# Splitting C on 48 partitions and moving the small steps around two layer norms from GpSimd to VectorE, in a Mamba layer with mixture of experts

## The chip, the cores and the metric

The kernel runs on one core of a Trainium2 chip. The metric is device time in microseconds (us), from three runs of the kernel before. Beside it stands one profiled execution, whose trace gives every duration below. The engines are named as the profile names them: PE (TensorE), PEld (its weight loads), DVE (VectorE), ACT (ScalarE), POOL (GpSimd), SP (SyncE, which issues most DMAs here). SBUF and PSUM are the on-chip memories; matmuls write PSUM.

## What is computed

The input is x of 8 sequences, 512 steps, 128 channels. First a layer norm and a Mamba block, then a layer norm and a feed-forward of 16 experts with one expert for each token and 256 places in each. Cut to what matters (`rsqrt`, `softplus` and the clamps as in the reference; conv over 4 steps):

```python
a    = layernorm(x, 1e-5)
xn   = a * rsqrt(mean(a * a) + 1e-6) * norm_w
xb, gate = split(xn @ W_in.T)            # 256 inner channels each
xc   = silu(conv(xb) + conv_b)
dt   = soft_clamp(softplus(xc @ W_dt.T + b_dt), 0.001, 0.1)
Bp, Cp = xc @ W_B.T, xc @ W_C.T          # 16 states
def step(h, t):                          # h: [8, 256, 16]
    h = h * exp(soft_clamp(dt[t] * A)) + dt[t] * Bp[t] * xc[t]
    fac = minimum(20 / sqrt(sum(h * h)), 1)   # one number a sequence
    h = where(t % 10 == 0, h * fac, h)
    y = einsum('bdn,bn->bd', h, Cp[t]) + D * xc[t]
x1  = x + a + scale * ((y * silu(gate)) @ W_out.T)
out = x1 + top1_moe(layernorm(x1, 1e-5), Wg, w1, w2)
```

The state is rescaled by the norm of the whole state once in ten steps, so the scan falls into pieces of ten steps with a norm between them.

## The kernel before

**Segments and windows.** The 512 steps are 52 segments of ten (the last has two); six segments (s = 0 to 5) make a window of 60 steps, nine windows in all (w = 0 to 8). A tile of the scan has 128 channels on its partitions; its columns are 256 rows (two halves of the channels, 16 states, 8 sequences) of 11 places: the state that the segment starts from, and ten steps.

**One segment.** POOL makes dt x B x xc for both halves (`products`, L832, two instructions of 1280 columns), with B spread to all partitions by a DMA. ACT makes the decays (`decay`, L973, four parts into PSUM) from tanh rows it made before (`row_tanh`, L1083). DVE runs four scans (`scan`, L1357: 902, 506, 902 and 506 columns), each as soon as its decay stands. ACT squares the last states (L983), PE sums them (`norm_sum`, L1721), DVE reduces that to 8 numbers (`take_norm`, L1325), POOL raises them to the power -1/2 (`root`, L862), PE spreads the factor over the partitions (`norm_spread`, L1727), and DVE multiplies the last state by it (`restart`, L1331). That is the loop from segment to segment.

**C.** The scanned states are multiplied by C in place and then summed over the states by PE (`sum_y`, L1749). For states 8 to 15 POOL does the product (`c_last`, L846) with C spread by a DMA. For states 0 to 7 DVE does it (`c_mult`, L1408, in three pieces: states 0 to 3, 4 to 5, 6 to 7) with C in PSUM, where PE has spread it (`spread_c`, L1736): a matmul in bf16 of a matrix of ones with 24 rows, which are 8 states by 3 bf16 parts of the number, each on its own diagonal block and zero elsewhere. POOL makes the three parts by subtracting the upper half of a number twice (`split_c`, L857, two instructions on 16 partitions of 480 columns). SP then stores them into the diagonal of a zeroed DRAM array (`store_c`, L664, three DMAs at s = 4), from which each segment's 24 rows are loaded (`load_cd`, L677).

**Background of a window.** Projections, convolution, gates and the two layer norms of other windows are laid between these steps by hand; the order in each engine's program is the order of the calls in its loop over segments. The statistics of the input's norm (`ln_in`, L1255 to L1260) stand on DVE at s = 4, after the second piece of `c_mult`. From them POOL makes, in `ln_pool` (L789 to L797), for the first norm and for the norm over it: two sums of variance and epsilon, the negated mean, two powers, two biases and one scale, six instructions a window spread over s = 0, 1 and 2. ACT applies them (`norm_x`, `add_norm`). The second layer norm: `add_out` (L1420) at s = 2 and `out_stats` at s = 3 on DVE, `out_pool` (L866 to L871, four instructions) on POOL between the two halves of the products at s = 3, `make_h2` on ACT. `make_u` (L819) makes dt x xc for a window, on POOL.

**Start and end.** The first windows' preparation runs ahead of the loop; there `split_c(0)` stands on POOL ahead of the first `make_u`. After the last segment come the last norms (`out_pool`, `root_last`), routing, gathering of tokens, and the 16 experts.

Of the kernel before, what the change touches and what calls it, by code (L numbers as in the profile page):

```python
# [12 lines left out]
P = 128  # L13
# [9 lines left out]
LNK = 6  # L23
# [12 lines left out]
def mamba_moe(nc, x, norm_w, W_in, conv_w, conv_b, W_dt, b_dt, W_B, W_C, A_log, D_param, W_out,  # L36
# [36 lines left out]
    with ExitStack() as ctx:  # L73
# [37 lines left out]
        nmean2 = sb("nmean2", [P, TILES])  # L111
# [40 lines left out]
        cs = sb("cs", [NST, PARTS, SPW * BS])  # L152
        cdg = sb("cdg", [P, 2, CP0 * BS])
# [49 lines left out]
        ld_cd = [sem(f"ld_cd{r}") for r in range(2)]; st_cz = sem("st_cz"); st_cd = sem("st_cd")  # L203
# [410 lines left out]
        def _(sp):  # L614
# [23 lines left out]
            sp.wait_ge(const_dve, 5)  # L638
            for q in range(2):
                sp.dma_start(cdg_d[q].rearrange("s k n c -> (s k n c)").rearrange("(p c) -> p c", p=12 * B),  # L640
                             cdg[0:12 * B].rearrange("p q c -> p (q c)")[:, 0:SPW * PARTS * CP0 * CP0 * BS // (12 * B)]).then_inc(st_cz, 16)

# [9 lines left out]
            def store_c(v):  # L652
                sp.wait_ge(cs_ready, v + 1)
                sp.dma_start(c_d[v].rearrange("s n c -> n s c"),
                             cs[CP0:NST, 0].rearrange("p (s c) -> p s c", c=BS)).then_inc(st_c, 16)
                at_least(sp, cb_done, 2 * SPW * (v - 1))
                if v == 0:
                    sp.wait_ge(st_cz, 32)
                sp.wait_ge(cs_split, 2 * (v + 1))
                for part in range(PARTS):  # L660
                    d = cdg_d[v % 2]
                    d = bass.AP(tensor=d.tensor, offset=d.offset + part * CP0 * CP0 * BS,
                                ap=[[(CP0 + 1) * BS, CP0], [PARTS * CP0 * CP0 * BS, SPW], [1, BS]])
                    sp.dma_start(d, cs[0:CP0, part].rearrange("p (s c) -> p s c", c=BS)).then_inc(st_cd, 16)  # L664
# [1250 lines left out]
```

## Time and profile before

| | |
|---|---|
| median of three runs | 702.69 us (701.66 to 703.97) |
| the profiled execution | 703.21 us, of it 701.4 us span |
| PE busy | 614.2 us, 88% |
| POOL busy | 592.2 us, 84%, 411 instructions |
| DVE busy | 557.3 us, 79%, 892 instructions |
| ACT busy | 517.8 us, 74%, 1011 instructions |
| TensorE clock granted, mean | 0.963 |

The span is the time from the profile's first instruction to its last; the profiled execution's own time is 1.8 us longer. Busy shares are means over the whole span, in which the start (to about 50 us) and the tail of the experts (from about 550 us) differ from the loop in the middle; a window of the loop is read by itself.

### The profile page before, as it was taken

How to read it: one execution, taken by the hardware profiler on the slowest of the kernel's cores; microseconds unless marked ns; L12 is line 12 of the kernel's file. 1: busy time of each engine (PE TensorE's matmuls, PEld its weight loads, DVE VectorE, ACT ScalarE, POOL GpSimd, SP SyncE). 2: the span in 40 equal slices, each digit the busy share in tenths (PEclk: the TensorE clock that was granted, in tenths of full speed). 3: DMA queues.
4: the chain of work that ended last, by engine and by line, in shares of the span. 5: the costliest groups of instructions: out<-in, count | busy, mean ns of one | idle time of the engine just before them, and what ended most of it. 6: DMA issues, size and time to landing. Idle time of an engine off the chain costs nothing.

```text
span 701.4 us, 12866 instructions
## 1 busy us (share of the span) xinstructions
PE 614.2 (88%) x4108; PEld 477.9 (68%) x4108; DVE 557.3 (79%) x892; ACT 517.8 (74%) x1011; POOL 592.2 (84%) x411
## 2 busy tenths in 40 slices
PE   7589989989889998989999898999989893599774
PEld 6247676767767776767767676767767782589664
DVE  6558899999899999999999998989998985613221
ACT  3699989999989998998999899899978512112120
POOL 5279999999999999999999999998899961266775
PEclk9979999999999999999999999999999996689997
DMA  5241523245245423724542262334225305346540
GB/s 142 84 155 64 185 91 131 81 119 196 64 154 160 137 66 106 219 69 148 129 155 84 89 207 92 119 98 151 90 95 165 97 2 122 102 128 199 183 146 32
DMA packets 60753, 85.21 MB, mean 121 GB/s; under 512 B 14321, under 2 KB 40214, under 8 KB 60686
## 3 DMA queue, kind: packets, MB, share of 16 engines
q1 hardware_dynamic: 57176, 78.05, 36.1%
q0 software_dynamic: 2560, 6.08, 2.9%
q8 instruction: 33, 0.54, 0.3%
q10 hardware_dynamic: 950, 0.27, 0.2%
q14 instruction: 34, 0.28, 0.1%
HBM read 72.27 MB, written 12.32 MB: 121 GB/s over the span
## 4 chain that ended last, share of the span: by engine, by line
POOL 58%; issue 22%; PE 10%; DMA 4%; DVE 4%; POOLq 1%; ACTq 0%; SPq 0%; ACT 0%; DVEq 0%
POOL h L832 27%; POOL h L846 18%; POOL u L819 3%; PE ps L586 3%; PE ps L573 3%; POOL cs L857 2%; POOL fac L862 2%; DMA z<-rows_d,gidx 2%; POOL lnp L793 1%; POOL rstd L869 1%; PE ps L1633 1%; POOL out_dram L396 1%; PE ps L553 1%; DMA b0b<-b_d 1%; POOL z L388 1%
## 5 line engine op out<-in xcount | busy, mean ns | idle before, releaser
L1357 DVE TENSOR_TENSOR_SCAN h<-ps,h 128x902 f32<-128x902 f32 x204 | 320.0, 1608 | 22.6 <-ACT ps L973 14.5
L832 POOL TENSOR_TENSOR h<-u,scr 128x1280 f32<-128x1280 f32 x104 | 283.4, 2743 | 2.9
L1749 PEld LDWEIGHTS ps<-h,ident 128*128 128x128 f32 x1632 | 226.3, 191 | 21.6 <-issue 17.8
L1749 PE MATMUL ps<-h,ident 128*128 128x160 f32 x1632 | 232.7, 301 | 0.9 <-issue 0.5
L1083 ACT ACTIVATE z<-dtb,asc 128x240 f32<-128x240 f32 (+3 forms) x432 | 201.6, 537 | 0.1
L973 ACT ACTIVATE ps<-z 128x820 f32<-128x820 f32 (+1 forms) x208 | 137.7, 687 | 30.4 <-DVE h L1357 26.7
L846 POOL TENSOR_TENSOR h<-h,scr 128x1280 f32<-128x1280 f32 (+1 forms) x52 | 138.1, 2655 | 0.6 <-DVE h L1373 0.6
L1408 DVE TENSOR_TENSOR h<-h,ps 128x640 f32<-128x640 f32 (+1 forms) x155 | 87.7, 577 | 0.2
L1633 PE MATMUL ps<-xnT,wT 128*128 128x488 f32 x144 | 72.2, 613 | 0.0
L983 ACT ACTIVATE sqb<-h 128x208 f32<-128x208 f32 x102 | 45.0, 441 | 24.8 <-DVE h L1357 22.0
L388 POOL DMA_INDIRECT z<-rows_d,gidx x32 | 33.3, 1041 | 34.8 <-DVE gidx L494 25.3
L1721 PEld LDWEIGHTS ps<-sqb,sel 128*8 128x8 f32 x832 | 28.0, 90 | 45.4 <-ACT sqb L983 36.4
L1721 PE MATMUL ps<-sqb,sel 128*8 128x33 f32 x832 | 34.7, 194 | 27.2 <-ACT sqb L983 17.8
L422 ACT COPY h<-ps 128x256 f32<-128x256 f32 x16 | 6.0, 373 | 61.0 <-PE ps L561 61.0
L862 POOL TENSOR_TENSOR fac<-s,neghalf_e 8x1 f32<-8x1 f32 x52 | 27.5, 529 | 21.6 <-DVE s L1325 20.8
L1727 PEld LDWEIGHTS ps<-ident,fac 8*128 8x128 f32 x104 | 15.4, 184 | 42.6 <-POOL fac L862 42.5
L396 POOL DMA_INDIRECT out_dram<-z,sidx x32 | 31.9, 998 | 13.6 <-issue 7.7
L1331 DVE SCALAR_TENSOR_TENSOR h<-ps,h 128x256 f32<-128x256 f32 x52 | 32.0, 615 | 14.3 <-PE ps L1727 14.3
L511 DVE TENSOR_SCALAR h<-ps 128x512 f32<-128x512 f32 x16 | 11.1, 692 | 35.4 <-PE ps L573 35.4
L1633 PEld LDWEIGHTS ps<-xnT,wT 128*128 128x128 f32 x144 | 26.3, 198 | 15.5 <-issue 13.7
L1652 PE MATMUL ps<-xc,wT 128*128 128x488 f32 x72 | 34.3, 597 | 0.4 <-DVE xc L1314 0.4
L586 PEld LDWEIGHTS ps<-z,h 128*128 128x128 f32 x256 | 32.5, 200 | 0.7
(202 smaller groups left out, 811.7 us busy)
## 6 DMA issues: line engine op xcount, KB each, us to landing
scr<-b_d SPq DMA_DIRECT2D x52, 640.0 KB, 4.5
scr<-c_d SPq DMA_DIRECT2D x52, 320.0 KB, 4.7
z<-in_L_ffn_w_dram SPq DMA_DIRECT2D x32, 256.0 KB, 3.2
cdg<-cdg_d SPq DMA_DIRECT2D x52, 60.0 KB
xx_d<-xx SPq DMA_DIRECT2D x8, 256.0 KB, 2.0
xxr<-xx_d SPq DMA_DIRECT2D x8, 256.0 KB, 2.7
rows_d<-h2b SPq DMA_DIRECT2D x16, 120.0 KB, 2.1
rows_d<-xxr SPq DMA_DIRECT2D x16, 120.0 KB, 2.2
```

The costliest lines, as they stand in the source:

```text
L586: ins = pe.matmul(ps[:, 6 + q, t * P:(t + 1) * P], hTs[:, q, c, t * P:(t + 1) * P], w2s[:, e % WR, c, :], start=(c == 0), stop=(c == FC - 1))
L832: pool.tensor_tensor(hr[:, hf * RH:(hf + 1) * RH, 1:SLOT].rearrange("p (n b) t -> p n b t", b=B), us.unsqueeze(1).to_broadcast([P, NST, B, ...
L846: pool.tensor_tensor(m, m, cc4[:, S % RING, :].rearrange("p (r t) -> p r t", t=SEG)[:, :, 0:n] .unsqueeze(1).to_broadcast([P, H, NP * B, n ...
L862: pool.tensor_tensor(fac8[:], s8[:], neghalf_e[0:B, 0:1], ALU.pow).then_inc(rec_done, 1)
L973: act.activation(region(G)[:, 0:(r1 - r0) * SLOT].rearrange("p (r c) -> p r c", c=SLOT)[:, :, 1:1 + n], zall[:, r0:r1, SEG * s:SEG * s + n ...
L983: act.activation(sq_r[:, r0 // B:r1 // B, :], rows(h, S % RING)[:, r0:r1, SEG].rearrange("p (r b) -> p r b", b=B), ACT.Square).then_inc(sq ...
L1083: act.activation(zrow[:, k, :, t0:t1], dtb[:, v % 2, hf, :].rearrange("p (b c) -> p b c", b=B)[:, :, 1 + t0:1 + t1], ACT.Tanh, scale=asc[: ...
L1357: dve.tensor_tensor_scan(hs, region(G)[:, 0:(r1 - r0) * SLOT], hs, 0.0, ALU.mult, ALU.add).then_inc(gscan, 1)
L1408: dve.tensor_tensor(m, m, ps[:, bk, c0:c0 + (n1 - n0) * BS].rearrange("p (r t) -> p r t", t=SEG)[:, :, 0:n] .unsqueeze(1).to_broadcast([P, ...
L1633: ins = pe.matmul(bankc((PA, PB)[hf]), wT[:, hf * TAPS + k, :], xnT[:, :, k:k + COLS], start=False, stop=(k == TAPS - 1))
L1721: ins = pe.matmul(ps[0:B, YB, NCOL:NCOL + SQC], sel[:, b, :], sq_b[:, b, :], start=(b == 0), stop=(b == B - 1))
L1749: pe.matmul(ps[:, YB, 0:H * BS], ident[:], hr[:, :, n * B:(n + 1) * B, 0:SEG], start=(n == 0), stop=False)
```

## The change

C: DVE or ACT copies the 16 rows of C as before into `cs`. SP stores the first 8 rows to DRAM (`c0_d`, at s = 2 now, with the other 8 rows) and loads them back as 48 rows of 80 columns, one for each state and segment of the window (`load_cq`, first in SP's turn of s = 3). POOL splits there (`split_c`, two instructions on 48 partitions of 80 columns), now between the two halves of the products at s = 3 and at the start behind the first segment's products. SP stores the three parts (`store_cd`, one DMA at s = 4), and each segment loads three rows of 640 columns, one for each part. `spread_c` is a matmul with 3 rows in place of 24. The zeroing of the 24-row buffer on DVE and of its DRAM array goes.

Norms: the sums of variance and epsilon, the biases and the scale are made by DVE, the last of each bias in one instruction with the negation. For the input's norm: both sums in one instruction at the end of `ln_in`, biases and scale in `ln_bias`, two instructions at s = 2 ahead of `add_out`. For the second: one sum at the end of `out_stats`, the bias in `out_bias` at s = 3. POOL keeps the powers alone (`ln_power` one each at s = 0 and s = 1, `out_power`, `root_last`).

```diff
             def store_c(v):
                 sp.wait_ge(cs_ready, v + 1)
+                sp.dma_start(c0_d[v].rearrange("(s n) c -> n s c", n=CP0),
+                             cs[0:CP0].rearrange("p (s c) -> p s c", c=BS)).then_inc(st_c0, 16)
                 sp.dma_start(c_d[v].rearrange("s n c -> n s c"),
-                             cs[CP0:NST, 0].rearrange("p (s c) -> p s c", c=BS)).then_inc(st_c, 16)
...
-                for part in range(PARTS):
...
-                    sp.dma_start(d, cs[0:CP0, part].rearrange("p (s c) -> p s c", c=BS)).then_inc(st_cd, 16)
+                             cs[CP0:NST].rearrange("p (s c) -> p s c", c=BS)).then_inc(st_c, 16)
+
+            def load_cq(v):
+
+                sp.wait_ge(st_c0, 16 * (v + 1))
+                at_least(sp, st_cd, 16 * v)
+                sp.dma_start(cq[:, 0, :], c0_d[v]).then_inc(ld_cq, 16)
+
+            def store_cd(v):
                 sp.wait_ge(cs_split, 2 * (v + 1))
+                sp.dma_start(cd_d[v].rearrange("k r c -> r k c"), cq[:]).then_inc(st_cd, 16)
...
+            def ln_power(v, k):
+
+                if k == 0:
+                    pool.wait_ge(ln_eps, v)
                     at_least(pool, xx_made, v)
                     at_least(pool, xn_ready, v)
...
+                pool.tensor_tensor(lnp[:, k, :], lnp[:, 6 + k, :], neghalf_e[:], ALU.pow).then_inc(ln_small, 1)
...
+            def out_power(o):
+                pool.wait_ge(ve2_made, o + 1)
                 pool.tensor_tensor(rstd2[:], ve2[:], neghalf_e[:], ALU.pow).then_inc(rstd2_done, 1)
...
                 ln_stats(v, src, bst, mv, ready, count, stat_step, ln_stat)
+                if v > 0:
+                    dve.wait_ge(ln_stat, v + 1)
+                    dve.tensor_tensor(lnp[:, 6:8, :], mv[:, :, 1].unsqueeze(1).to_broadcast([P, 2, TILES]),
+                                      eps2[:], ALU.add).then_inc(ln_eps, 1)
+
+            def ln_bias(v):
+
+                dve.wait_ge(ln_small, LNK * v)
+                dve.scalar_tensor_tensor(out=lnp[:, 2:4, :], in0=mv[:, :, 0].unsqueeze(1).to_broadcast([P, 2, TILES]),
+                                         scalar=-1.0, in1=lnp[:, 0:2, :], op0=ALU.mult, op1=ALU.mult).then_inc(ln_made, 1)
+                dve.tensor_scalar(lnp[:, 4, :], lnp[:, 0, :], 1.0, None, ALU.add).then_inc(ln_made, 1)
...
             def out_stats(o):
...
+                dve.wait_ge(st2_done, o + 1)
+                at_least(dve, rstd2_done, o if o < NWIN - 1 else 0)
+                dve.tensor_tensor(ve2[:] if o < NWIN - 1 else lnp[:, 6, :], m2[:, :, 1], eps_ln,
+                                  ALU.add).then_inc(ve2_made, 1)
+
+            def out_bias(o):
+
+                dve.wait_ge(rstd2_done, o + 1)
+                dve.scalar_tensor_tensor(out=nbias2[:], in0=mv2[:, :, 0], scalar=-1.0, in1=rstd2[:],
+                                         op0=ALU.mult, op1=ALU.mult).then_inc(out_made, 1)
...
                 c_mult(S, 0, 4, 6)
 
                 n0 = 6
+                if s == 2 and v2 < NWIN:
+                    ln_bias(v2)
+                if s == 3 and 0 <= o < NWIN - 2:
+                    out_bias(o)
```

DVE's program around s = 2 and s = 3 of the window w = 1, before: from the reduction of the norm (L1325) at s = 2 through `add_out` (L1420), the restart (L1331), the first scan of s = 3 (L1357, 902 columns), `out_stats` (L1255 to L1260) to the second scan (506 columns).

```order
L1325 TENSOR_REDUCE s<-ps 8x1
L1408 TENSOR_TENSOR h<-h,ps 128x2x16x10
L1420 SCALAR_TENSOR_TENSOR xxr<-ps,rs,xxr 128x512
L1408 TENSOR_TENSOR h<-h,ps 128x2x16x10
L1331 SCALAR_TENSOR_TENSOR h<-ps,h 128x256
L1357 SCALAR_TENSOR_TENSOR h<-ps,h 128x902
L1255 BN_STATS bst<-xxr 128x6 x4
L1258 MEMSET pad 128x1
L1260 BN_AGGR mv<-bst 128x2 x4
L1357 SCALAR_TENSOR_TENSOR h<-ps,h 128x506
```

And with the change, the same stretch: `ln_bias` (L1251, L1253) stands ahead of `add_out` (L1407), and the sum of variance and epsilon (L1416) behind the last aggregate.

```order
L1312 TENSOR_REDUCE s<-ps 8x1
L1395 TENSOR_TENSOR h<-h,ps 128x2x16x10
L1251 SCALAR_TENSOR_TENSOR lnp<-mv,lnp 128x8
L1253 TENSOR_SCALAR lnp<-lnp 128x4
L1407 SCALAR_TENSOR_TENSOR xxr<-ps,rs,xxr 128x512
L1395 TENSOR_TENSOR h<-h,ps 128x2x16x10
L1318 SCALAR_TENSOR_TENSOR h<-ps,h 128x256
L1344 SCALAR_TENSOR_TENSOR h<-ps,h 128x902
L1231 BN_STATS bst<-xxr 128x6 x4
L1234 MEMSET pad 128x1
L1236 BN_AGGR mv<-bst 128x2 x4
L1416 TENSOR_TENSOR ve<-mv,eps 128x4
L1344 SCALAR_TENSOR_TENSOR h<-ps,h 128x506
```

The two instructions of `ln_bias` are now ahead of `add_out` and of the last piece of C, and the second scan of s = 3 has one more instruction before it.

DVE's program at s = 4, with the change: statistics of the input (`ln_in`, L1231 to L1236) and behind them the new sum for both norms (L1245), then the last piece of C (L1395). Before, the last piece of C followed the aggregate.

```order
L1231 BN_STATS bst<-xt 128x6 x4
L1234 MEMSET pad 128x1
L1236 BN_AGGR mv<-bst 128x2 x4
L1245 TENSOR_TENSOR lnp<-mv,eps 128x8
L1395 TENSOR_TENSOR h<-h,ps 128x2x16x10
```

One instruction of 8 columns has come between the aggregate and the last piece of C.

POOL's program at s = 3 of the window w = 1, before: power of the norm (L862), C of the upper states (L846), the split (L857), the first half of the products (L832), the four steps of the second norm (L866 to L871), the second half, and the next power.

```order
L862 TENSOR_TENSOR fac<-s,neghalf_e 8x1
L846 TENSOR_TENSOR h<-h,scr 128x2x64x10
L857 TENSOR_TENSOR cs<-cs 16x480 x2
L832 TENSOR_TENSOR h<-u,scr 128x128x10
L866 TENSOR_TENSOR ve<-mv,eps 128x4
L867 TENSOR_TENSOR nmean<-mv,minus 128x4
L869 TENSOR_TENSOR rstd<-ve,neghalf_e 128x4
L871 TENSOR_TENSOR nbias<-nmean,rstd 128x4
L832 TENSOR_TENSOR h<-u,scr 128x128x10
L862 TENSOR_TENSOR fac<-s,neghalf_e 8x1
```

And with the change:

```order
L850 TENSOR_TENSOR fac<-s,neghalf_e 8x1
L835 TENSOR_TENSOR h<-h,scr 128x2x64x10
L821 TENSOR_TENSOR h<-u,scr 128x128x10
L845 TENSOR_TENSOR cq<-cq 48x80 x2
L854 TENSOR_TENSOR rstd<-ve,neghalf_e 128x4
L821 TENSOR_TENSOR h<-u,scr 128x128x10
L850 TENSOR_TENSOR fac<-s,neghalf_e 8x1
```

The first half of the products now follows C directly; the split, shorter, and one power stand between the halves, and three instructions are gone.

## Rows read from the trace of the kernel before

**Rows 1.** Page, the chain that ended last: shares of the span by engine.

```profile
POOL 58%; issue 22%; PE 10%; DMA 4%; DVE 4%; POOLq 1%; ACTq 0%; SPq 0%; ACT 0%; DVEq 0%
```

**Rows 2.** One window: us, busy (count) of PE, PEld, DVE, ACT, POOL; PEclk, DMA share, GB/s.

```profile
305.15:367.56 62.41, 58.08 (x406) 44.58 (x405) 57.85 (x85) 57.60 (x112) 60.20 (x40) 1.00 0.41 128
```

**Rows 3.** Waits, 180 to 490 us: engine and what, releaser: us, times, longest.

```profile
POOL fac L862 <- DVE s L1325: 8.1, 13, 1.5
...
DVE h L1357 <- ACT ps L973: 5.9, 19, 0.5
```

**Rows 4.** DVE's timeline, 321 to 346 us: start, us, line, operation [idle before].

```profile
321.95 0.73 DVE L1420 SCALAR_TENSOR_TENSOR xxr<-ps,rs,xxr 128x512 f32<-128x512 f32 x1
...
326.68 0.28 DVE L1260 BATCH_NORM_AGGREGATE mv<-bst 128x2 f32<-128x6 f32 x3
...
334.92 0.62 DVE L1331 SCALAR_TENSOR_TENSOR h<-ps,h 128x256 f32<-128x256 f32 x1 [0.64 <-PE ps L1727]
...
339.12 3.14 DVE L1357 TENSOR_TENSOR_SCAN h<-ps,h 128x902 f32<-128x902 f32 x2 [0.31 <-ACT ps L973]
...
345.02 0.45 DVE L1408 TENSOR_TENSOR h<-h,ps 128x320 f32<-128x320 f32 x1
```

**Rows 5.** POOL's timeline in the same stretch.

```profile
321.71 0.53 POOL L862 TENSOR_TENSOR fac<-s,neghalf_e 8x1 f32<-8x1 f32 x1 [0.82 <-DVE s L1325]
322.21 2.69 POOL L846 TENSOR_TENSOR h<-h,scr 128x1280 f32<-128x1280 f32 x1
324.87 2.03 POOL L857 TENSOR_TENSOR cs<-cs 16x480 f32<-16x480 f32 x2
...
333.91 0.53 POOL L862 TENSOR_TENSOR fac<-s,neghalf_e 8x1 f32<-8x1 f32 x1
...
344.16 2.69 POOL L846 TENSOR_TENSOR h<-h,scr 128x1280 f32<-128x1280 f32 x1
```

**Rows 6.** ACT's timeline in the same stretch.

```profile
333.61 4.74 ACT L1083 ACTIVATE z<-dtb,asc 128x240 f32<-128x240 f32 x12
```

**Rows 7.** DVE's and POOL's timelines at the start, cut to single instructions.

```profile
7.16 0.55 DVE L1447 TENSOR_SCALAR z<-z,conv_c 128x128 f32<-128x128 f32 x1
7.63 0.27 DVE L1447 TENSOR_SCALAR z<-z,conv_c 128x128 f32<-128x128 f32 x1
7.82 0.63 DVE L1447 TENSOR_SCALAR z<-z,conv_c 128x128 f32<-128x128 f32 x1
...
7.01 0.61 POOL L886 TENSOR_TENSOR cbr<-cbr 1x256 f32<-1x256 f32 x1
7.70 0.67 POOL L886 TENSOR_TENSOR cbr<-cbr 1x256 f32<-1x256 f32 x1
```

**Rows 8.** The same views at 33 us; source view of L819: least/median/most ns.

```profile
33.33 0.63 DVE L1492 TENSOR_TENSOR sqb<-h 128x256 f32<-128x256 f32 x1
...
33.43 1.61 POOL L819 TENSOR_TENSOR u<-dtb,xc 128x488 f32<-128x488 f32 x1 [4.92 <-DVE h L1487]
...
L819 POOL TENSOR_TENSOR u<-dtb,xc x18: 1206/1212/1612, 33.4 to 533.8; 128x488 f32<-128x488 f32 x18
```

**Rows 9.** Timelines of DVE and POOL at 14 us.

```profile
14.24 0.47 DVE L1462 TENSOR_SCALAR diag_d<-ident,dpar 128x128 f32<-128x128 f32 x2
...
14.37 0.20 POOL L789 TENSOR_TENSOR lnp<-mv,eps 128x8 f32<-128x8 f32 x1 [1.47 <-DVE mv L1260]
```

**Rows 10.** Groups of instructions by line and shape: busy us, mean ns, idle before.

```profile
L832 POOL TENSOR_TENSOR h<-u,scr 128x1280 f32<-128x1280 f32 x104 | 283.4, 2743 | 2.9
...
L502 DVE TENSOR_TENSOR scr<-scr 128x32 f32<-128x32 f32 x2 | 0.4, 191 | 0.1
```

**Rows 11.** Timelines of POOL and PE at the first segment; DMA issues: KB, us to landing.

```profile
39.84 8.13 POOL L832 TENSOR_TENSOR h<-u,scr 128x1280 f32<-128x1280 f32 x3
...
46.44 0.38 PE L1736 MATMUL ps<-cdg,ones_b 24*128 24x480 bf16 x1
...
b_d<-bsb SPq DMA_DIRECT2D x9, 30.0 KB, 1.6
```

More of the change, by code:

```diff
@@ L22 @@
 RING = 3
-LNK = 6
+LNK = 2
 EPS_LN, EPS_RMS = 1e-5, 1e-6
@@ L151, in mamba_moe @@
         b0b = sb("b0b", [P, NST, B])
[L152 to L153 removed]
+        cs = sb("cs", [NST, SPW * BS])
+        cq = sb("cq", [SPW * CP0, PARTS, BS])
+        c3 = sb("c3", [PARTS, 2, CP0 * BS])
         yg = sb("yg", [P, 2, H, B, GRID])
@@ L202, in mamba_moe @@
         ld_cc = [sem(f"ld_cc{r}") for r in range(RING)]
-        ld_cd = [sem(f"ld_cd{r}") for r in range(2)]; st_cz = sem("st_cz"); st_cd = sem("st_cd")
+        ld_cd = [sem(f"ld_cd{r}") for r in range(2)]; st_c0 = sem("st_c0"); ld_cq = sem("ld_cq"); st_cd = sem("st_cd")
         st_b = sem("st_b"); st_c = sem("st_c"); st_b0 = sem("st_b0"); st_xx = sem("st_xx")
@@ L635, in _ @@
                 sp.dma_start(xxr[q * GRID:(q + 1) * GRID, :, :], xq[q, WIN - 3:WIN - 3 + GRID]).then_inc(ld_x1, 16)
[L638 to L641, printed above, removed]
             def store_xx(v):
@@ L732, in _ @@
             spread_cp(0)
+            load_cq(0)
+            store_xx(1)
+            store_cd(0)
             load_cd(0)
-            store_xx(1)
             for S in range(NSEG):
                 w, s = place_of(S)
+                if s == 3 and w + 1 < NWIN:
+                    load_cq(w + 1)
                 if S + 2 < NSEG:
@@ L850, in split_c @@
             def split_c(v):
-                pool.wait_ge(cs_ready, v + 1)
-                at_least(pool, st_cd, 16 * PARTS * v)
+                pool.wait_ge(ld_cq, 16 * (v + 1))
                 for part in range(1, PARTS):
-                    src = cs[:, part - 1]
-                    pool.tensor_tensor(cs[:, part], src, upper_half(src), ALU.subtract).then_inc(cs_split, 1)
+                    src = cq[:, part - 1]
+                    pool.tensor_tensor(cq[:, part], src, upper_half(src), ALU.subtract).then_inc(cs_split, 1)
                     pool.wait_ge(cs_split, 2 * v + part)
@@ L894, in _ @@
             pool.iota(sidx[:], [[0, NT]], base=NT, channel_multiplier=NT).then_inc(const_pool, 1)
-            for part in range(4):
-                ln_pool(1, part)
-            split_c(0)
+            for k in range(2):
+                ln_power(1, k)
             pool.wait_ge(pre_done, 1 + H)
@@ L913, in _ @@
                     if s == (0 if w > 0 else 1):
-                        ln_pool(v2, 0)
-                        ln_pool(v2, 1)
-                    if s == (1 if w > 0 else 2):
-                        ln_pool(v2, 2)
-                    if s == 2:
-                        ln_pool(v2, 3)
-                if s == 3 and v1 < NWIN:
-                    split_c(v1)
+                        ln_power(v2, 0)
+                    if s == 1:
+                        ln_power(v2, 1)
                 if s == 4 and v1 < NWIN:
@@ L925, in _ @@
                     products(S + 1, [0])
+                    if s == 3 and v1 < NWIN:
+                        split_c(v1)
                     if s == 3 and 0 <= o < NWIN - 2:
-                        out_pool(o)
+                        out_power(o)
                     products(S + 1, [1])
@@ L1467, in _ @@
             make_xc(0, 1)
+            ln_bias(1)
             norm_x(1)
@@ L1552, in _ @@
                 out_stats(o)
+            out_bias(NWIN - 2)
             norm_last()
```

82 lines of the change are left out of this document (25 added, 57 removed).

## The prediction

> **What bounds the kernel now.** I read the chain of waits first. It puts 58% of the span on GpSimd (POOL) [rows 1], and in one window of six segments POOL is busy 60.20 of 62.41 us, against 57.85 for VectorE (DVE) [rows 2]. That looks like a POOL-bound kernel, and the change takes work off POOL. The waits say otherwise. In the five windows between 180 and 490 us POOL itself stood 13 times before its power of the norm because DVE's sum was not there, 8.1 us together, and DVE stood 19 times before a scan for ScalarE's (ACT's) decays, 5.9 us [rows 3]. An engine that waits for another several times a window cannot set its length.
>
> So I followed one window by the timelines. Where does DVE wait for POOL? The clearest place is before the restart at 334.92: 0.64 us for the spread factor, whose power POOL began at 333.91 because it was still busy [rows 4, 5]. But the third scan of that segment, at 339.12, waits another 0.31 us for ACT's decay, and ACT is then at the end of twelve tanh in a row, from 333.61 to 338.35 [rows 4, 6]. ACT began these when the last scan of the segment before ended, and the restart plays no part. If the restart comes 0.64 us earlier, the scan still starts at 339.12. The loop that sets the window runs last scan, ACT's tanh and decay, third scan; and, in the segments whose third scan shows no wait for ACT (s = 3 and s = 5), through DVE alone.
>
> **Off GpSimd.** Per window four small steps of the first norm, three of the second and most of two splits go. Taking the splits at their whole 2.0 us [rows 5] is an upper end for that part. By the loop above, the lower end is nothing: the only wait for POOL that this removes, 0.64 us, turns into a wait for ACT. I take nothing for windows 0 to 6. In window 7 ACT has little left and the gain may stand; I let it cancel that window's own cost.
>
> **Onto VectorE.** Five instructions a window, of 4 or 8 columns. The nearest row for such a size is 191 ns for 128x32 [rows 10]; behind one another they cost less, some 0.1 us each, and one that must wait for the instruction just ahead costs its whole length plus the gap, about 0.22 us (estimates from that row). Three places are on the loop:
> - both epsilons (`ln_in`), s = 4, between the statistics and the last C product at 345.02 [rows 4], in windows 0 to 5: 6 times;
> - the two biases (`ln_bias`), s = 2, where `add_out` started at 321.95 [rows 4], in windows 1 to 6 (window 0 waits for TensorE there anyway): 6 times, 0.2 us;
> - the second norm's epsilon (`out_stats`), s = 3, after the last aggregate, 326.68 + 0.28 [rows 4]: windows 1 to 6, 6 times.
>
> The fifth, `out_bias`, falls before the restart that waits 0.64 us, and before ACT's 0.31 us: it is covered up to 0.95 us.
>
> **What they run into.** All five have all their operands in SBUF, and there POOL is nearly always at work. At the start of the trace such neighbours hold each other up. DVE's `tensor_scalar` at L1447 takes 0.27 us when it starts with POOL idle, at 7.63. The one at 7.16 takes 0.55 and ends 0.09 us after POOL's instruction of 7.01 to 7.62; the one at 7.82 takes 0.63 and ends 0.08 us after POOL's of 7.70 to 8.37 [rows 7]. The other way round, DVE's product with both inputs in SBUF at 33.33 lies on the one POOL instruction L819 that takes 1612 ns where the median is 1212 [rows 8]. In the steady windows before, no DVE instruction of that kind exists: they read PSUM or one SBUF operand.
> The Trainium skill, page "SBUF — State Buffer", section "Who interferes with whom", has it as a rule: a VectorE instruction with two SBUF inputs and a GpSimd instruction that reads SBUF exclude each other, and whichever began first keeps the shared ports to its end. Rows 7 and 8 agree with it; that a two-input step on DVE stands behind a long POOL product is shown by no row.
>
> So each step waits for the POOL instruction that runs when it is due:
> - The epsilons at s = 4 are due about 345.14, in POOL's product of 344.16 + 2.69 = 346.85 [rows 5]. The last C product then starts about 0.1 us later, 346.95 for 345.02: 1.9 us, x6 = 11.2 (1.86 each).
> - The second norm's epsilon is due at 327.0, 0.2 us later with `ln_bias`. POOL now goes from its product, ended at 324.90 [rows 5], straight to the first half of the next products, 2.74 us by the group's mean [rows 10]: until 327.6. A delay of 0.65 us against now, x6 = 3.9.
> - `ln_bias` and `out_bias` come 0.25 us after the small power began (321.71) and 0.25 us before the long product (322.21) [rows 4, 5]. A small POOL step does not seem to hold DVE: at 14.24 two `tensor_scalar` of the same form run with a POOL step of 8 columns in their middle, both together 0.47 us [rows 9], no longer than undisturbed ones. They slip through: 0.2 x 6 = 1.2, and nothing for `out_bias`.
>
> **C.** The matmuls that spread it keep their columns; loads shrink from 24 rows to 3. The new way by DRAM (store, load on 48 partitions, split, store, load) has time in the windows: C is copied at s = 2 and first used a segment after s = 5, and the load on 48 partitions, issued at the top of s = 3, has the first half product to land before POOL needs it. SP's queue stands for the first store there some 2 us, ahead of a B spread that is needed a segment later. At the start it has not: the split now stands behind the first segment's products, and the second half of these is the first third of the 8.13 us that begin at 39.84, so it ends near 42.6; split until 43.4, a store and a load at 1.6 us or more each plus issue, and the rows are there at about 47.3, where TensorE took them at 46.44 [rows 11]. Its sum of the norm is queued behind: +0.7 us, bounds 0 and 2.
>
> **Sum.** 11.2 + 3.9 + 1.2 + 0.7 = 17.0 us, less 0.2 in window 7: 16.8. Against the profiled execution's 703.21 us (701.4 of span and 1.8 around it) that is 720.0; the median of the runs is 0.5 lower, so **719.5 us**. With a served-last step (one more POOL instruction, 1.2 us for L819) the first term grows to 18; with steps that come due 0.7 us later in the product it falls to 7: 715 to 727, and with the bounds of the others 712 to 730 for this case.
>
> **Rivals.**
> - *Every POOL instruction holds DVE, the small power too.* Then a bias step stands behind the power and the long product: from 321.95 to 324.90, 2.95 us x 6 = 17.7: 737. If `out_bias` does too, 2.95 less the covered 0.95, x7 = 14: 751. [Rows 9] speak against it, but they show a step of another operation. By the rule of the Trainium skill cited above, taken to the letter, the sum would be this one, 737 to 751, not 719.5; in the trace of before only rows 9 come near to telling.
> - *No hold-up.* Only lengths count: 6 x (0.22 + 0.2 + 0.23) + 0.7, less 0.6 in window 7 = 4.0: 706.7. For it: the new steps are tiny, and [rows 7] are of another operation.
> - *No hold-up, and part of the POOL gain kept*: 7 x 0.64 = 4.5 pays for the 4.0: about 702.5, no change. That needs ACT to be early at s = 4, against [rows 6].
> - *GpSimd does set the pace (faster).* The mechanism is the restart of s = 3: the 0.64 us for POOL and, if ACT's tanh really wait on something POOL releases, the 0.31 us behind it go in seven windows, and the new steps lie in gaps: 7 x 0.95 = 6.7: 696. It decides if ACT's twelve tanh start earlier with POOL; for it speaks only the chain [rows 1], which follows a busy engine backwards and does not ask who could have waited.
>
> **How the numbers follow.** Chances: the forecast 0.48, all POOL instructions hold 0.15, no hold-up 0.17, no change 0.12, faster 0.08. A measurement of this kernel tells 0.3%, 2.1 us, from no change. Slower by more than that are the first three: 0.80; within it 0.13 (no change and a little of the last); faster 0.07. The range 703.5 to 746 holds the forecast (0.48), no hold-up (0.17), most of the first rival (0.11) and a third of no change (0.04).
>
> **What would show it.** Right: at s = 4 DVE's two-input step of 8 columns lasts near 1.7 us, or the engine idles as long before it, and ends with POOL's long product; segment s = 4 to 5 is 1.9 us longer; the two biases take 0.2 us together; POOL's wait before its power grows in each segment; the restart of s = 3 no longer waits for POOL, and the third scan after it waits near 0.9 us for ACT. Wrong: all five steps at 0.1 to 0.2 us (no hold-up), or a bias step near 3 us (first rival), or a window shorter than 62.4 us (POOL was the bound).

## The result and the profile after

The changed kernel takes **842.15 us** (median of 8 runs, 840.76 to 844.17) where the kernel before takes 703.41 (8 runs): 1.1972 times as long, 95% interval 1.1953 to 1.1992. It is slower, as forecast, but by 139 us, not by 17.

The page's busy times (us, share of the span of 838.4 us, instructions) and the head of its chain of waits:

```profile
PE 659.0 (79%) x4108; PEld 517.2 (62%) x4108; DVE 680.3 (81%) x932; ACT 521.3 (62%) x1011; POOL 568.6 (68%) x354
...
PE 31%; POOL 21%; DVE 20%; issue 18%; ACT 5%; DMA 3%; POOLq 1%; ACTq 0%; DVEq 0%; SPq 0%
PE ps L1753 12%; POOL h L821 12%; DVE nbias L1422 6%; POOL h L835 6%; DVE h L1344 5%; DVE lnp L1251 3%; ACT z L1060 3%; PE ps L587 2%; PE ps L574 2%; PE ps L1637 2%; PE ps L1725 2%; PE ps L1683 2%; PE ps L1666 2%; DMA z<-rows_d,gidx 1%; POOL u L808 1%
```

POOL's work has shrunk by 24 us and its place in the chain from 58% [rows 1] to 21%. DVE is busy 123 us longer with 40 more instructions. Two of the new steps stand in the chain by name, `nbias` (L1422) and `lnp` (L1251). In the groups by line and shape (busy us and mean ns of one behind the bar) the three slow ones and the fast one are:

```profile
L1422 DVE SCALAR_TENSOR_TENSOR nbias<-mv,rstd 128x4 f32<-128x4 f32 x8 | 66.6, 8319 | 0.0
...
L1251 DVE SCALAR_TENSOR_TENSOR lnp<-mv,lnp 128x8 f32<-128x8 f32 x8 | 39.5, 4940 | 0.0
...
L1245 DVE TENSOR_TENSOR lnp<-mv,eps 128x8 f32<-128x8 f32 x8 | 17.1, 2133 | 0.3
...
L1416 DVE TENSOR_TENSOR ve<-mv,eps 128x4 f32<-128x4 f32 x8 | 1.8, 220 | 0.3
```

An instruction of 4 columns lasts 8.3 us on average. Its own work is not that: `out_bias` takes 0.15 us at the end of the kernel, where POOL is quiet, and 9.47 to 9.50 us each of the seven times in the loop. The steps as they follow on DVE's timeline, the answers to [rows 4]; the two starts of `add_out` (L1407) are a window apart:

```profile
347.86 2.83 DVE L1245 TENSOR_TENSOR lnp<-mv,eps 128x8 f32<-128x8 f32 x1
...
390.92 5.62 DVE L1251 SCALAR_TENSOR_TENSOR lnp<-mv,lnp 128x8 f32<-128x8 f32 x1
...
396.54 0.74 DVE L1407 SCALAR_TENSOR_TENSOR xxr<-ps,rs,xxr 128x512 f32<-128x512 f32 x1
...
401.57 0.16 DVE L1416 TENSOR_TENSOR ve<-mv,eps 128x4 f32<-128x4 f32 x1
...
408.04 9.47 DVE L1422 SCALAR_TENSOR_TENSOR nbias<-mv,rstd 128x4 f32<-128x4 f32 x1
...
478.76 0.74 DVE L1407 SCALAR_TENSOR_TENSOR xxr<-ps,rs,xxr 128x512 f32<-128x512 f32 x1
```

And POOL's timeline around the steps that begin at 390.92 and at 408.04:

```profile
390.68 0.53 POOL L850 TENSOR_TENSOR fac<-s,neghalf_e 8x1 f32<-8x1 f32 x1 [1.38 <-DVE s L1312]
391.18 2.68 POOL L835 TENSOR_TENSOR h<-h,scr 128x1280 f32<-128x1280 f32 x1
393.83 2.68 POOL L821 TENSOR_TENSOR h<-u,scr 128x1280 f32<-128x1280 f32 x1
396.48 0.70 POOL L845 TENSOR_TENSOR cq<-cq 48x80 f32<-48x80 f32 x2
...
407.79 0.53 POOL L850 TENSOR_TENSOR fac<-s,neghalf_e 8x1 f32<-8x1 f32 x1 [2.18 <-DVE s L1312]
408.29 2.68 POOL L835 TENSOR_TENSOR h<-h,scr 128x1280 f32<-128x1280 f32 x1
410.94 1.20 POOL L808 TENSOR_TENSOR u<-dtb,xc 128x488 f32<-128x488 f32 x1
412.11 5.38 POOL L821 TENSOR_TENSOR h<-u,scr 128x1280 f32<-128x1280 f32 x2
```

A window is 82.22 us long for 62.41 before [rows 2]. `ln_bias` is due at 390.92, inside POOL's power, and ends at 396.54: not with the power (391.21), not with the product with C (393.86), but 0.06 us after the next step, a split, has begun. `out_bias` is due at 408.04, again inside the power, and ends at 417.51, when POOL has finished the power, C, `make_u` and both halves of the products and has nothing left to do. The profile counts all of it as busy time: no row shows DVE waiting. What waits is everyone else. The views of waits (us in total, times, longest):

```profile
POOL fac L850 <- DVE s L1312: 154.7, 50, 11.8
...
DVE yg L1329 <- PE ps L1765: 17.3, 13, 3.0
```

POOL's wait before its power has gone up to 154.7 us, from 20.8 in the whole trace before. DVE's wait for TensorE's sum over the states, 17.3 us here, is a second effect; behind `out_bias` it is shown below to be the clock.

### The profile page after: what moved, and what is told of

Its sections match the earlier page's. It is cut to its first block, busy times and chain, and to the rows that moved or that the text cites. A ratio compares the mean times of both kernels' runs of the same rounds, so it can differ in the third digit from the quotient of the medians.

```text
span 838.4 us, 12842 instructions
## 1 busy us (share of the span) xinstructions
PE 659.0 (79%) x4108; PEld 517.2 (62%) x4108; DVE 680.3 (81%) x932; ACT 521.3 (62%) x1011; POOL 568.6 (68%) x354
## 4 chain that ended last, share of the span: by engine, by line
PE 31%; POOL 21%; DVE 20%; issue 18%; ACT 5%; DMA 3%; POOLq 1%; ACTq 0%; DVEq 0%; SPq 0%
PE ps L1753 12%; POOL h L821 12%; DVE nbias L1422 6%; POOL h L835 6%; DVE h L1344 5%; DVE lnp L1251 3%; ACT z L1060 3%; PE ps L587 2%; PE ps L574 2%; PE ps L1637 2%; PE ps L1725 2%; PE ps L1683 2%; PE ps L1666 2%; DMA z<-rows_d,gidx 1%; POOL u L808 1%
## 5 line engine op out<-in xcount | busy, mean ns | idle before, releaser
L1753 PE MATMUL ps<-h,ident 128*128 128x160 f32 x1632 | 266.0, 328 | 64.7 <-DVE h L1395 63.9
L1753 PEld LDWEIGHTS ps<-h,ident 128*128 128x128 f32 x1632 | 260.3, 214 | 90.8 <-DVE h L1395 70.9
L850 POOL TENSOR_TENSOR fac<-s,neghalf_e 8x1 f32<-8x1 f32 x52 | 27.5, 529 | 154.9 <-DVE s L1312 154.7
L1395 DVE TENSOR_TENSOR h<-h,ps 128x640 f32<-128x640 f32 (+1 forms) x155 | 88.2, 579 | 0.8 <-PE ps L1740 0.5
L1637 PE MATMUL ps<-xnT,wT 128*128 128x488 f32 x144 | 74.4, 629 | 0.0
L1422 DVE SCALAR_TENSOR_TENSOR nbias<-mv,rstd 128x4 f32<-128x4 f32 x8 | 66.6, 8319 | 0.0
L1725 PE MATMUL ps<-sqb,sel 128*8 128x33 f32 x832 | 35.1, 195 | 20.8 <-ACT sqb L961 11.3
L1651 PE MATMUL ps<-xnT,wT 128*128 128x488 f32 x36 | 24.6, 777 | 32.7 <-DVE xxr L1407 32.7
L1251 DVE SCALAR_TENSOR_TENSOR lnp<-mv,lnp 128x8 f32<-128x8 f32 x8 | 39.5, 4940 | 0.0
```

The source lines that it names most:

```text
L1251: dve.scalar_tensor_tensor(out=lnp[:, 2:4, :], in0=mv[:, :, 0].unsqueeze(1).to_broadcast([P, 2, TILES]), scalar=-1.0, in1=lnp[:, 0:2, :], ...
L1395: dve.tensor_tensor(m, m, ps[:, bk, c0:c0 + (n1 - n0) * BS].rearrange("p (r t) -> p r t", t=SEG)[:, :, 0:n] .unsqueeze(1).to_broadcast([P, ...
L1422: dve.scalar_tensor_tensor(out=nbias2[:], in0=mv2[:, :, 0], scalar=-1.0, in1=rstd2[:], op0=ALU.mult, op1=ALU.mult).then_inc(out_made, 1)
L1637: ins = pe.matmul(bankc((PA, PB)[hf]), wT[:, hf * TAPS + k, :], xnT[:, :, k:k + COLS], start=False, stop=(k == TAPS - 1))
L1725: ins = pe.matmul(ps[0:B, YB, NCOL:NCOL + SQC], sel[:, b, :], sq_b[:, b, :], start=(b == 0), stop=(b == B - 1))
L1753: pe.matmul(ps[:, YB, 0:H * BS], ident[:], hr[:, :, n * B:(n + 1) * B, 0:SEG], start=(n == 0), stop=False)
```

## The experiments

All ratios are against the kernel before on the same chip. **Theory**, formed on the rows above: certain DVE steps cannot start while POOL works through a run of instructions without a break; they stand to the end of the run, however many instructions are in it. **Rivals**: the longer way of C makes the loss; the steps wait for an operand or for one instruction; the steps stand for any reason but the place of their operands.

**Which half.** `c_only` has the path of C alone and the norm steps of before, `norm_only` the norm steps alone.

> The kernel before with the change's path for C alone (48 partitions, three rows); the norm steps stay on POOL. Theory (the whole loss comes from DVE's new steps, which stand behind POOL's runs): no loss, 700 to 705 us against 703, a window 62.4 us long. Rival (the longer way of C through DRAM delays the spread or POOL's split): more than 10 us slower, with PE waiting for the three rows or POOL for the 48.

> The kernel before with the norm steps moved to DVE alone; C as before. Theory: nearly the whole loss. out_bias again 9.5 us, the sum of both epsilons 2.8 us. ln_bias tells where a run of POOL breaks, since the two old splits now stand behind the product with C: 2.9 us if DVE gets in ahead of a split, 3.9 us if only where the second split waits for the first, over 7 us if neither; 823, 830 or 856 us. Rival (the path of C makes the loss): 703 to 710 us.

`c_only`: 702.24 us, ratio 0.9984 (0.9971 to 0.9996). `norm_only`: 827.12 us, 1.1732 (1.1691 to 1.1773). The norm steps make the loss, and the path of C costs nothing. The busy times of `c_only` and the wait of POOL in it:

```profile
PE 619.0 (88%) x4108; PEld 480.6 (68%) x4108; DVE 556.7 (79%) x891; ACT 518.2 (74%) x1011; POOL 580.3 (83%) x411
...
POOL fac L866 <- DVE s L1327: 34.0, 44, 5.1
```

POOL has 12 us less to do than before (592.2), and it waits 34.0 us for DVE's sum (20.8 before); the window stays at 62.4 us, and the whole is 1.1 us faster. In `norm_only` `ln_bias` takes 2.96 us in place of 5.62, as the old split now follows the product with C:

```profile
381.57 2.97 DVE L1249 SCALAR_TENSOR_TENSOR lnp<-mv,lnp 128x8 f32<-128x8 f32 x1
...
381.83 2.68 POOL L830 TENSOR_TENSOR h<-h,scr 128x1280 f32<-128x1280 f32 x1
384.48 0.98 POOL L841 TENSOR_TENSOR cs<-cs 16x480 f32<-16x480 f32 x1
```

**Is it the run?** `pause` lets POOL wait for `out_bias` once a window, at one of three places:

```diff
+                hold = w % 3 if s == 4 and 0 <= o < NWIN - 2 else None
+                if hold == 0:
+                    pool.wait_ge(out_made, o + 1)
                 if S > 0:
                     c_last(S - 1)
+                if hold == 1:
+                    pool.wait_ge(out_made, o + 1)
...
                     make_u(v1, 0)
+                if hold == 2:
+                    pool.wait_ge(out_made, o + 1)
```

> The changed kernel; POOL waits once a window for out_bias, at one of three boundaries of its run: in windows 3 and 6 ahead of the product with C, in 1, 4 and 7 behind it, in 2 and 5 behind make_u. Theory (DVE gets in only where POOL's run of instructions breaks, however many are in it): out_bias lasts 0.4 us, 2.9 us and 4.1 us there, in place of 9.5; 842 less 2 x 9.1, 3 x 6.5 and 2 x 5.3, that is 48, and some 5 us for TensorE's clock: 785 to 795 us. Rival (out_bias waits for its operand or for one fixed instruction, not for the run): the same 9.5 us everywhere, and 842 us or more.

Measured 784.26 us, ratio 1.116 (1.1123 to 1.1197), just below the expected 785. `out_bias` in windows 3, 4 and 5, the others alike, and POOL's power around the first of them:

```profile
316.00 0.14 DVE L1429 SCALAR_TENSOR_TENSOR nbias<-mv,rstd 128x4 f32<-128x4 f32 x1
...
315.76 0.53 POOL L850 TENSOR_TENSOR fac<-s,neghalf_e 8x1 f32<-8x1 f32 x1 [2.19 <-DVE s L1319]
...
388.34 2.96 DVE L1429 SCALAR_TENSOR_TENSOR nbias<-mv,rstd 128x4 f32<-128x4 f32 x1
...
461.96 4.13 DVE L1429 SCALAR_TENSOR_TENSOR nbias<-mv,rstd 128x4 f32<-128x4 f32 x1
```

0.14, 2.96 and 4.13 us: the step ends where POOL is made to stop. The operand had been there all along, so it is no wait for data. With POOL stopped behind its power, `out_bias` begins and ends inside that power (315.76 to 316.29): this small step alone holds nothing. With stops further on, it stands to the stop, and so it waits for no one fixed instruction.

`lone` puts one needless DVE instruction of the same kind into the kernel before:

```diff
                 c_mult(S, 0, 4, 6)
+                if s == 3 and 0 <= o < NWIN - 2:
+                    dve.tensor_tensor(lone[:], neghalf_e[:], ones4[:], ALU.mult)
```

> The kernel before with one DVE instruction more a window, in windows 1 to 7: a product of 4 columns of two constants in SBUF at s = 3 behind the second piece of C, whose result nobody reads. Theory: 9.3 to 9.5 us each, some 66 us, and the clock's share of 5 to 9: 770 to 780 us. Rival (the stall needs something of the change: its operands' arrival, the shorter programs of POOL): 0.1 us each, 703 to 705 us.

Both missed: 702.21 us, ratio 0.9993 (0.9977 to 1.0009), with 0.68 to 0.77 us for six of the seven:

```profile
334.23 0.68 DVE L1535 TENSOR_TENSOR lone<-neghalf_e,ones 128x4 f32<-128x4 f32 x1
...
332.15 2.73 POOL L833 TENSOR_TENSOR h<-u,scr 128x1280 f32<-128x1280 f32 x1
334.85 0.53 POOL L863 TENSOR_TENSOR fac<-s,neghalf_e 8x1 f32<-8x1 f32 x1
335.35 2.70 POOL L847 TENSOR_TENSOR h<-h,scr 128x1280 f32<-128x1280 f32 x1
```

In the kernel before POOL is late there and still in its last product when the step is due; DVE gets in 0.03 us after that product's end, and the 0.7 us lie inside the restart's own wait of 0.64 us and ACT's 0.31 [rows 4]. So a step does stand in the kernel before, and without loss of time. But POOL goes on from the product to its power and to the product with C without a break, and the step does not stand through them: this speaks against the theory as it was put, and is not explained below.

**Which DVE steps stand?** `swap` exchanges the two instructions of `ln_bias`, so that the scale, with one tensor operand and a constant, comes first. `pointer` writes the biases as instructions of one column with the power as the scalar of each partition, and the epsilons as constants:

```diff
-                dve.scalar_tensor_tensor(out=nbias2[:], in0=mv2[:, :, 0], scalar=-1.0, in1=rstd2[:],
-                                         op0=ALU.mult, op1=ALU.mult).then_inc(out_made, 1)
+                for i in range(TILES):
+                    ins = dve.tensor_scalar(nbias2[:, i:i + 1], mv2[:, i, 0:1], rstd2[:, i:i + 1], -1.0, ALU.mult, ALU.mult)
+                ins.then_inc(out_made, 1)
...
-                    dve.tensor_tensor(lnp[:, 6:8, :], mv[:, :, 1].unsqueeze(1).to_broadcast([P, 2, TILES]),
-                                      eps2[:], ALU.add).then_inc(ln_eps, 1)
+                    for k, e in enumerate((EPS_LN, EPS_RMS * EPS_LN / (1.0 + EPS_RMS))):
+                        ins = dve.tensor_scalar(lnp[:, 6 + k, :], mv[:, :, 1], e, None, ALU.add)
```

`psum` keeps the three slow steps but copies one operand to PSUM right before each:

```diff
+            def into_psum(S, t, f):
+                dve.wait_ge(cb_done, 2 * S + 2)
+                dve.tensor_scalar(mps, t, f, None, ALU.mult).then_inc(ps_step, 1)
+                ps_steps[0] += 1
+                dve.wait_ge(ps_step, ps_steps[0])
```

> The changed kernel with the two instructions of ln_bias in the other order: the scale (one tensor operand in SBUF and a constant) first. Theory (two tensor operands in SBUF are needed): the scale 0.15 us, the bias behind it about 5.5 us; 842 us. Rival (whatever reads SBUF first stands): the scale 5.6 us, the bias 0.16 us.

> The changed kernel with each of DVE's five steps written so that it has one tensor operand in SBUF: the epsilons as immediates, the biases column by column with the power as the scalar of each partition (12 small instructions in place of two). Theory (two tensor operands in SBUF are what makes a step stand): each instruction 0.06 to 0.2 us, none above 0.3; 703 to 712 us. Rival (any DVE step that reads SBUF there stands, or the scalar operand counts as a second stream): out_bias still about 9 us in all, 800 us or more.

> The changed kernel; the three slow steps keep their form and place, but one operand is first copied to PSUM by a one-operand instruction. Theory: the copy 0.15 us, the step 0.2 us, a wait of 0.1 between; 703 to 712 us, and the granted clock back to 0.96. Rival (the steps stand for another reason than their operands' place): each again 2.8, 5.6 and 9.5 us, 842 us or more.

`swap` 841.59 us (one run), `pointer` 771.09 (ratio 1.0954, 1.094 to 1.0969), `psum` 756.87 (1.0758, 1.0744 to 1.0771). The theory as I had put it, two tensor operands in SBUF, fell in `swap`, where the scale stood and the bias behind it did not; `pointer` and `psum` missed their 703 to 712 us because of such steps too:

```profile
310.76 5.63 DVE L1251 TENSOR_SCALAR lnp<-lnp 128x4 f32<-128x4 f32 x1
...
L1252 DVE SCALAR_TENSOR_TENSOR lnp<-mv,lnp 128x8 f32<-128x8 f32 x8 | 1.2, 154 | 0.0
```

(The first is a row of the timeline, the second that of its group.) In `pointer` (first fence) and `psum` (second) the groups tell the forms apart; a mean of 4 to 5 us has one quick instruction from the quiet start in it:

```profile
L1257 DVE TENSOR_SCALAR lnp<-lnp 128x4 f32<-128x4 f32 x8 | 32.7, 4093 | 0.0
L1246 DVE TENSOR_SCALAR lnp<-mv 128x4 f32<-128x4 f32 x16 | 18.0, 1171 | 0.3
L1254 DVE TENSOR_SCALAR lnp<-mv,lnp 128x1 f32<-128x1 f32 x64 | 8.3, 194 | 0.0
...
L1427 DVE TENSOR_SCALAR nbias<-mv,rstd 128x1 f32<-128x1 f32 x32 | 4.5, 194 | 0.0
```

```profile
L1271 DVE TENSOR_SCALAR lnp<-lnp 128x4 f32<-128x4 f32 x8 | 37.7, 4713 | 0.0
...
L1245 DVE TENSOR_SCALAR ps<-mv 128x4 f32<-128x4 f32 x20 | 3.1, 153 | 0.2
...
L1269 DVE SCALAR_TENSOR_TENSOR lnp<-ps,lnp 128x8 f32<-128x8 f32 x7 | 1.2, 167 | 0.2
L1444 DVE SCALAR_TENSOR_TENSOR nbias<-ps,rstd 128x4 f32<-128x4 f32 x7 | 1.1, 162 | 0.2
```

What stood, where POOL was in a run: the steps with two tensor operands in SBUF, and a `tensor_scalar` of four columns from SBUF to SBUF (the scale, 5.36 us each in `psum`; the first of each pair of epsilons in `pointer`, 2.83). What did not: a `tensor_scalar` of one column (194 ns here, 144 for the scale in `free` below), a `tensor_scalar` of four columns that writes PSUM (153 ns), and a step with two tensor operands, one of them in PSUM (162 to 167 ns). `free` is `psum` with the scale as four instructions of one column:

> The run psum with the scale of the first norm (the one step that still stood there, 5.36 us in each of seven windows) written as four instructions of one column, the form that did not stand in pointer. Theory (a DVE step stands by its form, and these forms don't): no new step above 0.3 us; psum's 757 less 37.7 of standing and a tenth of that for TensorE's clock: 708 to 716 us. Rival (what stands is whatever comes first at that place, and the next step inherits it): again 5 us there, 755 us or more.

713.42 us, ratio 1.0157 (1.0136 to 1.0178). Nothing stands: no new step at the three places of the loop takes more than 0.2 us. The window is 63.6 us, 1.2 us longer than before. DVE is busy 8.0 us longer than in the kernel before (565.3 us), so the 11 us that are left fit the new instructions' own length and the waits between them; no run takes these apart.

**Where a run ends.** `split_first` puts the split ahead of the first half of the products.

> The changed kernel with the split ahead of the first half of the products at s = 3, so that it follows the product with C. Asks where a run of POOL breaks. If it breaks where POOL starts a split: ln_bias 2.9 us; if only where the second split waits for the first: 3.3 us; if at neither: over 5.6 us. Time 842 less 7 x 2.3 to 2.7 and a little for the clock: 820 to 826 us in the first two cases, 845 or more in the third.

821.73 us, 1.1707 (1.1664 to 1.1751); `ln_bias` 2.96 us, so DVE gets in just as the split begins. To see why a split and not a product, five kernels put one needless POOL instruction between the product with C and `make_u`, within the 9.5 us of `out_bias`, of three sorts each by window:

> The changed kernel with one needless POOL instruction a window between the product with C and make_u, in the stretch in which out_bias stands 9.5 us: 8 partitions by 1 column in window 3 and 6, 128 by 1 in 1, 4 and 7, 128 by 80 in 2 and 5. Asks what the steps share ahead of which DVE got in (the power on 8 partitions, the splits on 16 and 48). If it is that fewer partitions take part: 2.9 us in windows 3 and 6 and 9.7 in the others, 827 to 832 us. If it is that the next instruction is short: 2.9 us everywhere, 792 to 800 us. If neither: 9.6 us everywhere, 842 to 845 us.

> As the run small, but the needless POOL instruction (8 partitions by 1 column each) differs in kind: a float32 subtraction in windows 3 and 6, a power in 1, 4 and 7, a product with a bfloat16 operand in 2 and 5. Asks what the power and the split have that the product of small had not. The kind ahead of which out_bias ends after 2.9 us is the one that ends POOL's run; 9.6 us for each kind would leave it to something else.

> As the run kind: a float32 subtraction on 8 partitions by 80 columns in windows 3 and 6, a power on 128 by 4 in 1, 4 and 7, a subtraction with a bfloat16 operand on 128 by 80 in 2 and 5. If the kind decides and not the partitions, the power and the bfloat16 subtraction act here as they do on 8 partitions and 48: 2.9 us each, against 9.7 where neither does.

> As the run kind, the needless POOL instruction being: a product on 8 partitions by 1 column behind a wait for a semaphore that was given long before, in windows 3 and 6; the split's own form (bfloat16 subtraction, 48 partitions by 80) in 1, 4 and 7; a product on 8 by 1 that raises a semaphore in 2 and 5. If the split's form is what let DVE in: 2.9 us in 1, 4 and 7. If a wait, even one long satisfied, or a raised semaphore does: 2.9 us there. 9.6 us for the others.

> As the run kind: a power on 8 partitions by 1 column behind a satisfied wait (as the norm's power has one) in windows 3 and 6, the split's form behind a satisfied wait in 1, 4 and 7, a product on 8 by 1 whose end POOL itself waits for in 2 and 5. If form and wait together let DVE in: 2.9 us in the first two. The third holds a true pause of POOL: 3.1 us, and 9.6 if a pause that short doesn't do.

They took 843.44 us (ratio 1.2007, 1.1977 to 1.2037), 841.57, 817.55, 845.99 and 824.83 (the last four one run each). Small size, few partitions, a subtraction, a bfloat16 operand, the split's own form, a wait long satisfied and a raised semaphore all left `out_bias` at 9.6 to 10.0 us. Two things cut it to 2.97 us: a power on 128 by 4 (1.01 us long), and a product on 8 by 1 whose end POOL itself waits for, which the split also has (its second half waits for its first). The last, in `kind4`, beside the same product without that wait in `kind3`:

```profile
246.30 2.97 DVE L1433 SCALAR_TENSOR_TENSOR nbias<-mv,rstd 128x4 f32<-128x4 f32 x1
...
249.21 0.18 POOL L900 TENSOR_TENSOR extra<-tri,ident 8x1 f32<-8x1 f32 x1
249.47 1.22 POOL L809 TENSOR_TENSOR u<-dtb,xc 128x488 f32<-128x488 f32 x1
```

```profile
246.60 9.63 DVE L1431 SCALAR_TENSOR_TENSOR nbias<-mv,rstd 128x4 f32<-128x4 f32 x1
...
249.50 0.18 POOL L899 TENSOR_TENSOR extra<-tri,ident 8x1 f32<-8x1 f32 x1
249.65 1.21 POOL L809 TENSOR_TENSOR u<-dtb,xc 128x488 f32<-128x488 f32 x1
```

Where POOL has nothing ready behind the small product, and so pauses for 0.08 us (249.39 to 249.47), `out_bias` is over at 249.27; where `make_u` follows at once, it stands on. By the profile's times it gets in as the small product begins, ahead of the pause itself; how that comes about is not settled. Nor is it why a power on 8 by 1 did not let DVE in (`kind`, `kind4`) and did in `lone`.

**The clock.** `clock` gives TensorE 21 needless matmuls while `out_bias` stands:

```diff
                 pe.wait_ge(rec_done, k + 1)
+                w, s = place_of(k - 1)
+                if s == 3 and 1 <= w < NWIN - 1:
+                    for _ in range(21):
+                        pe.matmul(ps[:, YB, 2 * P + 16:4 * P], ones_w[:],
+                                  wT[:, 0:2, :].rearrange("p k c -> p (k c)")[:, 0:2 * P - 16], start=True, stop=True)
```

> The changed kernel with 21 needless matmuls of 240 columns ahead of the spread of the norm's factor at s = 3 of windows 1 to 7, so that TensorE works while out_bias stands. Theory (what the loss has over the 126 us of standing is TensorE's clock, at half after it idled): out_bias still 9.5 us, granted clock 1.00 in the stretch behind it, DVE's wait for the sum over the states there gone (1.4 to 1.8 us each), 828 to 834 us. Rival (the clock takes no part): 842 us, DVE waits as before.

830.48 us, 1.1849 (1.1785 to 1.1913), the four runs from 825.52 to 835.91: by the medians 12 us less than with the change alone, by the ratios 9. The stretch of `out_bias` and the two behind it, in the changed kernel and in `clock` (columns as in [rows 2]; `clock` one window earlier, where the changed kernel is at 0.50 behind `out_bias` too):

```profile
408.00:417.40 9.40, 2.95 (x8) 0.98 (x7) 9.40 (x2) 5.16 (x14) 9.40 (x5) 0.83 0.02 6
417.40:419.00 1.60, 0.00 (x0) 0.00 (x0) 1.59 (x4) 0.00 (x0) 0.09 (x1) 0.50 0.00 0
419.00:422.00 3.00, 2.90 (x11) 2.94 (x12) 2.88 (x2) 0.81 (x1) 0.00 (x0) 0.50 0.00 0
```

```profile
323.80:333.30 9.50, 9.50 (x46) 8.26 (x44) 9.50 (x3) 5.40 (x14) 9.50 (x5) 1.00 0.03 7
333.30:335.00 1.70, 1.70 (x5) 0.78 (x5) 1.57 (x5) 0.00 (x0) 0.01 (x1) 1.00 0.00 0
335.00:338.00 3.00, 3.00 (x23) 3.00 (x23) 3.00 (x2) 0.86 (x1) 0.00 (x0) 1.00 0.02 5
...
DVE yg L1329 <- PE ps L1770: 5.8, 5, 1.4
```

In the changed kernel TensorE works 2.95 of the 9.40 us, then nothing for 1.6, and the granted clock is 0.50, the lower of its two levels, while it sums the states. With work in the gap it is 1.00, and DVE's wait for the sum goes from 17.3 to 5.8 us in all.

**A cheap repair.** `pause_all` has POOL wait for each of the three steps (for `out_bias` and `ln_bias` ahead of the product with C, for the epsilons behind it).

> The changed kernel with a wait of POOL for each of the three steps that stand: for out_bias and for ln_bias ahead of the product with C, for the epsilons behind it. Theory: out_bias 0.15 us, ln_bias 0.2, the epsilons 1.7; the loss that is left is 6 x 1.6, some 1 us a window for the added instructions and POOL's pauses: 712 to 722 us. Rival (POOL's waits cost as much as DVE's): above 770 us.

717.93 us, 1.022 (1.0196 to 1.0244), with `out_bias` and `ln_bias` at 0.15 us and the epsilons at 1.66, the rest of the one product ahead of POOL's wait. Three waits give back 124 of 139 us. No version with the norm steps on DVE beats the kernel before; `c_only` is 0.16% faster, less than its own runs differ (700.28 to 705.54 us).

## Why the prediction was wrong, by its steps

- **POOL does not set the pace**: right. `c_only` takes 12 us off POOL and leaves the window at 62.4 us, and in `free` the instructions added to DVE lengthen the window by 1.2 us.
- **The new steps collide with POOL in SBUF**: right in kind, but operands in SBUF are not enough: a `tensor_scalar` of four columns stands and one of one column does not.
- **"So each step waits for the POOL instruction that runs when it is due"**: this is the step that failed. A step stands to the next break in POOL's run, through two to five instructions.
- *Epsilons at s = 4*, 1.86 us each (346.95 less 345.02, as its rows are read, is 1.93): 2.83. They stood through C and `make_u`, to the pause in which the products wait for `make_u`'s own end. The upper bound, one more instruction, held this one; with POOL made to wait behind the product, in `pause_all`, they took 1.66, near the forecast.
- *`ln_bias`*, 0.2, and *`out_bias`*, nothing: 5.62 and 9.48. "They slip through" rested on [rows 9], a step with a scalar of each partition beside a lone POOL step; neither the form nor the run was like. That a small POOL step alone holds nothing was right (0.14 us in `pause`); what was left out is that the product with C follows it without a break. These two make 0.2 x 6 + 0 into 106 us of DVE time, 39.5 and 66.6.
- *Second norm's epsilon*, 0.65: 0.16, since POOL already waited for it.
- *Start*, 0.7: nothing; the first spread of C began at 46.25 us against 46.44 [rows 11].
- **What was left out**: TensorE idles while DVE stands, and its clock falls; `clock` takes back 9 to 12 us by keeping it busy at one of the three places.
- The rival that every POOL instruction holds DVE had the right places for the two biases and gave 2.95 us each: 737 to 751. It fell by the same assumption, one or two instructions instead of the run, and its small power held nothing by itself.

The sum after: 123 us in the three slow groups, of which some 4 are their own work, and 15 more of waiting for the sum over the states (17.3 for 2.5 in the group of that line before), some 134 of 139 us.

The Trainium skill, page "SBUF — State Buffer", section "Who interferes with whom", says that whichever engine issues first has the shared pair for the whole instruction and the other fully blocks, and that `tensor_scalar` can enter a mode that contends too. The second agrees with `swap` (5.63 us for the scale), and [rows 7] are of this kind rather than of two tensor operands. Of the first, the runs agree that DVE blocks fully; but the end of one POOL instruction is not the end of the block here: 9.5 us over five of them, against 2.96 us when POOL stops behind the product with C. Nor does the order of the starts decide: `out_bias` is due 0.25 us before that product begins (408.04 and 408.29) and still stands behind it, so the rule gives that the small power holds too, but not the 2.95 us of that rival.

## What to carry to other kernels

Before moving a small step to VectorE, look at what GpSimd does at that moment and for how long without a break; here a step of a form that stands cost the rest of that stretch, and with it every engine that waited for VectorE. What helped here was an operand in PSUM, a one-column form, or a wait of GpSimd for the step at a chosen place. And a long DVE row whose shortest sibling takes 0.15 us is a wait, though the profile books it as work.

## What the runs showed of the hardware

- A waiting DVE step got in where POOL had to pause, be it for 0.08 us, and not where one POOL instruction followed another at once, over up to six of them (`kind`). The two exceptions are powers, on 128 by 4 in `kind2` and on 8 by 1 in `lone`: there it got in as the power began, though POOL did not pause.
- The four-column `tensor_scalar` from SBUF to SBUF stood 5.36 to 5.63 us at the place of `ln_bias` (4.66 in `pointer`, behind eight quick ones); with one column, or written to PSUM, it took 0.14 to 0.15 us at the same place.
- POOL's instructions did not get longer beside a standing DVE step: the product with C took 2.68 us for 2.69 before [rows 5].
